# Where the statistics of y are merged: at the joint between two stages, or at every fourth strip

**Profiler page.** The page is one execution under the profiler, slowest core; times in us unless marked ns, Lnnn a source line. Parts: engine busy times, 40 slices in busy tenths (PEclk is TensorE's granted clock), DMA queues, the critical chain, the costliest instruction groups (busy, mean ns, idle before and its releaser), DMA issues. The chain is left out here.

```text
span 11059.8 us, 205333 instructions
## 1 busy us (share of the span) xinstructions
PE 10538.7 (95%) x66084; PEld 8946.0 (81%) x66084; DVE 9242.7 (84%) x16479; ACT 7168.6 (65%) x11852; POOL 3679.7 (33%) x3715
## 2 busy tenths in 40 slices
PE   4999999999999999999969999999999999999999
PEld 4888888888888888888858888888888888888887
DVE  6989989899998999988867777777777777777777
ACT  4777777777777777778735555555555555555554
POOL 3444444444444444444322222222222222222222
PEclk9999999999999999999979999999999999999999
DMA  5323333232333333322257777677777767767775
GB/s 185 133 92 126 109 109 126 92 130 95 126 114 104 114 103 115 126 81 74 69 124 154 155 156 154 154 152 155 156 157 157 155 153 156 155 153 154 152 156 125
DMA packets 1162861, 1453.43 MB, mean 131 GB/s; under 512 B 215391, under 2 KB 1125023, under 8 KB 1125279
## 3 DMA queue, kind: packets, MB, share of 16 engines
q1 hardware_dynamic: 1161055, 1442.80, 51.6%
q10 hardware_dynamic: 1376, 6.13, 0.1%
HBM read 1040.11 MB, written 408.56 MB: 131 GB/s over the span
## 5 line engine op out<-in xcount | busy, mean ns | idle before, releaser
L1292 PE MATMUL ps_w<-zb,mat 128*128 128x512 f32 x4800 | 1925.6, 401 | 8.6
L1293 PE MATMUL ps_w<-zb,mat 128*128 128x512 f32 x4800 | 1906.4, 397 | 0.0
L1294 PE MATMUL ps_w<-zb,mat 128*128 128x512 f32 x4800 | 1904.9, 397 | 0.0
L634 POOL CAST xn_hi<-xs 96x512 fp32r<-96x512 f32 x1024 | 840.7, 821 | 3112.3 <-PE ps_qkv L659 2261.1
L1438 DVE SCALAR_TENSOR_TENSOR ob<-ps_w,prm,x 64x512 f32<-64x512 f32 x1920 | 1440.5, 750 | 515.6 <-PE ps_w L1344 476.8
L1243 ACT ACTIVATE z<-x,prm 64x384 f32<-64x384 f32 (+1 forms) x3072 | 1814.0, 662 | 58.8 <-DVE x L1369 51.1
L1185 POOL CAST mat<-raw 128x1280 fp32r<-128x1280 f32 (+1 forms) x288 | 464.7, 1631 | 3947.6 <-DMA raw<-vec 2351.3
L657 PE MATMUL ps_qkv<-wqkv_hi,xn_hi 96*128 96x288 f32 x4096 | 1388.9, 339 | 38.2 <-POOL xn_lo L636 19.9
L636 POOL TENSOR_TENSOR xn_lo<-xs,xn_hi 96x512 fp32r<-96x512 f32 x1024 | 1363.4, 1331 | 81.8
L658 PE MATMUL ps_qkv<-wqkv_lo,xn_hi 96*128 96x288 f32 x4096 | 1214.1, 296 | 0.0
L659 PE MATMUL ps_qkv<-wqkv_hi,xn_lo 96*128 96x288 f32 x4096 | 1211.8, 296 | 0.0
(11 more groups left out here) (196 smaller groups left out, 24154.1 us busy)
## 6 DMA issues: line engine op xcount, KB each, us to landing
xst<-in_x SPq DMA_DIRECT2D x96, 2048.0 KB, 13.8
xs<-in_x SPq DMA_DIRECT2D x128, 1536.0 KB, 8.9
y_scratch<-ys SPq DMA_DIRECT2D x128, 1536.0 KB, 9.5
out<-ob SPq DMA_DIRECT2D x768, 208.0 KB
xb<-in_x SPq DMA_DIRECT2D x576, 256.0 KB
yb<-y_scratch SPq DMA_DIRECT2D x576, 256.0 KB
raw<-vec SPq DMA_DIRECT2D x192, 320.0 KB, 4.2
raw<-vec SPq DMA_DIRECT2D x384, 160.0 KB, 3.9
```

The source lines that it names most:

```text
L1292: mm(out_, w[HI], xx[HI], start=start, stop=False)
L1293: mm(out_, w[HI], xx[LO], start=False, stop=False)
L1294: return mm(out_, w[LO], xx[HI], start=False, stop=stop)
```

**Old kernel.**

| | us |
|---|---|
| median of 3 runs | 11057.21 (11053.29 to 11059.47) |
| the profiled execution: time | 11061.64 |
| the profiled execution: span of the profile | 11059.8 |
| TensorE (PE) busy | 10538.7 (95%) |
| VectorE (DVE) busy | 9242.7 (84%) |
| ScalarE (ACT) busy | 7168.6 (65%) |
| GpSimd (POOL) busy | 3679.7 (33%) |

**Task.**

```python
# layer 0: x + L0(_gn(x))
def _L0_conv_ref(x, w_qkv, w_proj, gamma, beta):
    ...                                   # linear attention in windows of 16 x 16
    y = jnp.einsum('oc,bchw->bohw', w_proj, out)
    mean = y.mean(axis=(0, 2, 3), keepdims=True)
    var = y.var(axis=(0, 2, 3), keepdims=True)
    y = (y - mean) * jax.lax.rsqrt(var + BN_EPS)
    y = y * gamma[None, :, None, None] + beta[None, :, None, None]
    return y
...
# layer 1: x + L1(_gn(x)): a wavelet convolution in three levels beside a 5 x 5 one
```

**Modification.** The statistics of only four strips of y are kept (4 x 8 entries). When the last of the four has been counted, VectorE merges them into a mean and a variance (`merge_y`, 32 times in all, the last one behind the last strip) and copies the two into `body_y`. The joint no longer aggregates: it joins the four pairs of each image by seven formulas on small tiles. The addresses of the entries no longer depend on the loop's counter. The final line of the attention stage also waits for the last copy.

```diff
-        stat_y = until_params.enter_context(nc.sbuf_tensor("stat_y", [C, LAST * STAT], F32))
+        body_y = until_params.enter_context(nc.sbuf_tensor("body_y", [C, 4 * B * 2], F32))
...
+            stat_y = sb_("stat_y", [C, XS * PAIRS * STAT])
+            mv_y = sb_("mv_y", [C, 2])
...
                 def count_y(n, k, e):
 
-                    v.bn_stats(stat_y[:, bass.ds((n * PAIRS + e) * STAT, STAT)], ys[:, k % 2, e * 512:(e + 1) * 512]
-                               ).then_inc(y_counted, 1)
+                    at = (k * PAIRS + e) * STAT
+                    v.bn_stats(stat_y[:, at:at + STAT], ys[:, k % 2, e * 512:(e + 1) * 512]).then_inc(y_counted, 1)
+
+                def merge_y(n):
+
+                    dve.wait_ge(y_counted, (n + 1) * PAIRS)
+                    dve.sem_inc(y_turn, 1)
+                    v.bn_aggr(mv_y[:], stat_y[:]).then_inc(y_merged, 1)
+                    dve.wait_ge(y_merged, n // XS + 1)
+                    dve.sem_inc(y_turn, 1)
+                    v.tensor_copy(body_y[:, bass.ds(n // XS * 2, 2)], mv_y[:]).then_inc(y_kept, 1)
...
                         if e == 7:
                             sum_strip(before)
+                            if kb == XS - 1:
+                                merge_y(before)
                     if inside_(at, 1):
                         unit_k(u - 1, (j - 1) % 2)
...
                 dve.wait_ge(y_counted, LAST)
+                dve.wait_ge(y_kept, LAST // (XS * PAIRS))
...
-                for b in range(B):
-                    last = v.bn_aggr(mv[:, b, :], stat_y[:, b * 128 * STAT:(b + 1) * 128 * STAT])
-                link(last)
-                v.tensor_copy(mean_y[:], mv[:, :, 0])
-                link(v.tensor_copy(var_y[:], mv[:, :, 1]))
+                means_, vars_y = (body_y[:].rearrange("p (b m t) -> p t b m", b=B, t=2)[:, t] for t in range(2))
+                link(v.tensor_reduce(mean_y[:], means_, AX.X, ALU.add))
+                link(v.tensor_scalar(mean_y[:], mean_y[:], 0.25, None, ALU.mult))
+                tt(dev_y[:], means_, mean_y[:].unsqueeze(2).to_broadcast([C, B, 4]), ALU.subtract)
+                tt(dev_y[:], dev_y[:], dev_y[:], ALU.mult)
+                tt(dev_y[:], dev_y[:], vars_y, ALU.add)
+                link(v.tensor_reduce(var_y[:], dev_y[:], AX.X, ALU.add))
+                link(v.tensor_scalar(var_y[:], var_y[:], 0.25, None, ALU.mult))
```

More of the change, by code:

```diff
@@ L445, in wt_attention_kernel @@
             xy_summed, pool_turn = sem_("xy_summed"), sem_("pool_turn")
+            y_turn, y_merged, y_kept = sem_("y_turn"), sem_("y_merged"), sem_("y_kept")
             block = ph.enter_context(nc.Block())
@@ L890, in sem_ @@
                 return ph.enter_context(nc.semaphore(name))
-            mv = sb_("mv2", [C, B, 2])
+            dev_y = sb_("dev_y", [C, B, 4])
             mean_y, var_y, cxy, mean_n = (sb_(n, [C, B]) for n in ("mean_y", "var_y", "cxy", "mean_n"))
```

**Forecast.** It took the joint as serial and VectorE as pacing units with statistics of x, TensorE hardly waiting elsewhere. Added 32 us, saved 27 us, about 5 us slower: 11062 us predicted, 8 times in 10 between 11044 and 11076 us.

**Effect.** New time over old: 1.0054, so slower.

The changed kernel takes 11108.77 us (median of 6 runs, 11104.04 to 11120.79) against 11052.35 us before (6 runs beside it, 11044.07 to 11059.47): a ratio of 1.0054, 95% interval 1.0041 to 1.0067. It is 56 us slower, and lies above the predicted range.

The account below looks back on a forecast made before the run.

Parts of the forecast that it names:

- the forecast of the stage: Attention stage: 20 merges beside statistics of x cost 24 us and eleven others 7 us.
- The joint: Serial joint: eight aggregates and two copies (28.3 us) go, seven links (1.4 us) come; about 27 us shorter, gained in full.
- I put one merge at 1.2 us: Attention stage, ahead of `unit_k`: aggregate of 0.98 us plus the wait and copy, 38 us of VectorE in all.
- the 20 units with statistics of x: Attention stage: VectorE sets the pace there, so a merge costs its whole length, 24 us for 20 merges.
- the 11 others: Units without statistics of x: each merge costs what exceeds VectorE's slack, about 0.65 us, 7 us for eleven.
- the slack: Units without statistics of x: VectorE waits 0.54 us each for TensorE, 38.0 us in 71 units, absorbing part of a merge.
- A merge's cost ends with its unit: Attention stage: the prediction charged each merge in its own unit only, with no term for the unit behind.
- The fixed addresses should change nothing: `count_y` on VectorE: fixed addresses bring no change, since these instructions already follow without idle time.

**Why the prediction was wrong.**

**Main cause.** The small merges cost the attention stage 85 us, where 31 us were forecast, and the joint gives back only 25 us of it; the kernel is 56 us slower by the medians, 60 us by the traces up to the end of the joint. With the merges left out and all else of the change kept, the units in which they had stood are as long as before, and the kernel took 11026 us against 11051 us. Of the 85 us, 58 are the units in which a merge keeps TensorE waiting for VectorE, and 32 the units behind them, nearly all of it behind the 18 merges where TensorE's granted clock falls to half; elsewhere the stage is 5 us shorter. So of the 54 us that the forecast of the stage missed, 27 lie in the size of one merge and 32 in a loss that it did not have, less those 5.

**The joint: right.** The forecast was 27 us less for the eight aggregates and two copies, against 1.2 us for the last merge, which lies behind the last strip. The timeline has 25.25 us less with the last merge in it, and 26.8 us less in the kernel without merges.

**"I put one merge at 1.2 us": wrong, this step failed first.** The aggregate was sized well (1.02 us measured, 0.98 us forecast). But a merge stands ahead of `unit_k`, a reciprocal and a multiplication on VectorE for whose result TensorE waits, and what it puts in their way is more than its own work. At the 20 merges beside statistics of x, `unit_k` starts 2.1 us later: behind the aggregate come 0.25 us of waiting for its result and a copy of 0.72 to 0.75 us, where 0.17 us is its length alone. The copy stands just where GpSimd runs a subtraction of 1.25 us on SBUF, and ends with it, 0.02 us behind it at all 20; moved by some microseconds it took 0.15 us. At the 11 other merges the copy escapes, and `unit_k`'s multiplication is held instead (1.26 to 1.39 us instead of 0.56). The Trainium skill's page "SBUF — State Buffer" (SBUF: two separate sides) says that VectorE and GpSimd share one pair of ports, which a VectorE operation takes in a mode of two ports or, against a GpSimd operation that reads SBUF, with two inputs from SBUF, and that whichever starts first holds it to its end. The trace fits that, with 0.73 against 0.15 us for the same copy and 1.26 against 0.56 us for the multiplication, whose two inputs lie in SBUF; in which mode the copy ran it does not show.

With the copy moved behind `unit_k`, a merge puts about the forecast 1.2 us ahead of it, and the losses come out near the forecast: 26.8 us in the 20 units with statistics of x (24 us forecast), 8.1 us in the 11 others (7 us forecast). Part of that is luck: in the 20 the multiplication took 1.12 us instead of 0.85, held by GpSimd, which the forecast did not have, and in the 11 the slack was nearer 0.4 than 0.54 us (1.1 us more ahead of `unit_k`, 0.73 us lost). In the change itself the two groups lost 36.1 and 22.2 us: 1.8 us each in the first, as the multiplication no longer met GpSimd there (0.56 us instead of 0.85), and 2.0 us each in the second, where the forecast had 0.65 us.

**A merge's cost ends with its unit: wrong, this step failed too.** The forecast has no term for the unit behind a merge. But TensorE waited 2.16 us at 20 merges, in place of 0.37 us, and 1.71 us at the 11 others, in place of nothing; 18 of these 31 waits were followed by a stretch with its granted clock at 1.2 instead of 2.4 GHz, and the next unit took mostly 1.6 us more, up to 2.96 us: 32 us in all. After equal waits without a fall the next unit lost 0.14 us at most. With products of no use filling the wait, and VectorE's work as in the change, the clock fell nowhere behind the merges and that loss was 0.8 us in all, against 41.6 us in the same kernel without them. As the merge's own unit lost as much as before with the wait filled (60.3 us against 58.3), this loss is not the pipeline filling up again. The Trainium skill's page "TensorE: Matmul & The Clock Gate" (What's actually happening) says that a gate sets this clock by how busy TensorE has lately been; the trace agrees in that the falls went when the wait was filled.

**"The fixed addresses should change nothing": right, as far as the units show.** Without merges, no unit where one had stood differs from before by more than 0.04 us, and with the change the units that have no merge in or just ahead of them are 5 us shorter in sum.

**What stays open.** Why the clock falls after some waits and not after others of the same length was not tried. The length alone does not order them: it fell behind 10 of 20 waits of 2.16 us, but behind 8 of 11 of 1.71 us, and with the copy moved behind `unit_k` behind 5 of 20 of 1.71 us and 1 of 11 of 0.55 us. The range, up to 11076 us, lies 14 us over the forecast: it had room for a merge of up to about 1.6 us (0.45 us more at 31 merges), and for no second loss.

**What to carry to other kernels.**

Work that is moved from a serial joint into a pipelined stage is not priced by its busy time but by what it adds ahead of the result that the bottleneck engine waits for there: count its own waits, and look which operation of GpSimd it, or the operation behind it, will meet. Here the same work cost the attention stage 39 us instead of 85 once its copy stood behind that result, and the kernel's time came back to that of before within the noise (11052 us against 11051, interval 12 us less to 23 us more). And where a change adds a wait of TensorE, look in the trace for falls of its granted clock behind it: they charge the next unit too.

**What the runs showed of the hardware.**

TensorE's granted clock fell to half behind 18 of 31 waits of 1.71 or 2.16 us here, behind 22 of 31 in the kernel with the unrolled loop, and behind none of the 31 when products filled the wait. Which of VectorE's operations is held by GpSimd depends on a few tenths of a microsecond: the copy (0.17 to 0.75 us), the multiplication of `unit_k` (0.56 to 1.39 us) or the product of y and x (1.21 to 2.29 us). And TensorE's loop over four strips instead of one cost 19 us outside the merges with no products added, and 89 us with ten; idle at the start of a strip with nothing to wait for rose from 16.4 us to 59.0 and 97.0 us. The Trainium skill's page "Runtime: NRT & Kernel Launch" (Instruction fetch mechanics) says that a jump whose target is not at hand has to fetch it first; the idle time at the loop's ends fits that, but no run here singles it out.
